# VectorE's order in the scan stage of a two-layer convolution block: two scans, then the next two products with B, and y added behind both spreads of B

## The chip, the cores and the metric

The kernel runs on one core of one Trainium2 chip. The metric is the device time of one execution in microseconds (us); lower is better. The core has five engines that run at the same time and wait for one another through semaphores: TensorE (PE, matmul), VectorE (DVE), ScalarE (ACT), GpSimd (POOL) and SyncE (SP, here only for DMAs). Each engine works off its own instruction list in order.

## The reference, cut to what matters

Layer 0 finds, for each pixel, its eight most similar neighbours and runs a small feed-forward net; the change does not touch it. Layer 1 is a selective scan over the 48 x 48 image in four directions, with 192 channels and 16 states each, for 4 images:

```
dlt = softplus(einsum(dlt, dt_proj_w) + dt_proj_b)
dA  = dlt * A_log                       # per channel and state
phi = exp(-cumsum(dA))
dbx = dlt * B * xs
h   = phi * cumsum(dbx / (phi + 1e-12))
y   = einsum('bkdln,bknl->bkdl', h, C) + Ds
... four directions summed, layer norm, gate, two convolutions, squeeze-and-excite
```

For each position, channel and state n, the kernel computes a guard g = sigmoid(...), the term v = g * (dlt * x) * B, the recurrence h = a * h + v with the decay a = exp(-dlt * A), and then y = sum over n of h * C.

## The kernel before

Each of the 4 images goes through one loop body. In the scan stage the 192 channels of four directions are cut into 6 sequences (QS) of 128 rows and 2304 positions. Each sequence is cut in thirds of 768 positions (PC), so there are 18 runs (RUNS) r for each image; each run has 16 pieces, one for each state n. A piece is t = 16 r + n, a tile of 128 x 768 fp32. 288 pieces (PIECES) for each image, 1152 in the program. The first third of a sequence (here called i = 0) starts its scans from 0.0; the second and third (i = 1 and 2) start from CARRY, a column that ScalarE copied (L739).

One piece passes the engines like this (lines of the profile):

- ScalarE: `decay` (L727, exp) into a ring slot A, and `guard` (L741, sigmoid) into a ring slot G. The rings have 12 slots (RING); a decay waits until y of piece t-12 has been added, a guard until the product with C of piece t-12 is done. ScalarE goes in blocks of four: guards 0-3, decays 0-3, raw dt of the next run (L657), decays 4-7, the softplus of the next run (L669, L675, L678, L684), guards 4-11, decays 8-15, guards 12-15. Exp, sigmoid and ln each need a table load of their own (1.28 us).
- GpSimd: `guard_dlt_x` (L506) multiplies G by dlt * x; three pieces later (LEAD) `after_scan` (L521) multiplies h by C for the ten states of BY_POOL = 0, 1, 2, 3, 4, 7, 10, 11, 14, 15. So it runs gu(t), product(t-3), gu(t+1), ... It also does `cubic` (L488) behind gu(3), a step of the softplus, and dlt * x of the next run (L497).
- TensorE: `broadcast` (L1044) spreads a row of B over 128 partitions into one of two PSUM areas (V_BANK, by t's parity), as soon as the scan two pieces earlier has freed it; `add_y` (L1071) adds the product of piece t-3 (LAG) into the PSUM area of y; for the six states of BY_DVE = 5, 6, 8, 9, 12, 13 it spreads C too, into the single area C_BANK, and `dt_product` (L998) uses that area once a run, so the spread of C for state 12 waits until ScalarE has copied raw dt out of it (DT_USED).
- VectorE: `times_b` (L1393) multiplies G by the spread B in PSUM, the scan (L1407) runs the recurrence, and for the states of BY_DVE the product with C (L1417) is made there. Beside them stand, once a run, log1p behind state 2 (L1328), `y_run` of the previous run (L1361, L1364, L1368, L1371) and dlt (L1333) behind state 3, and the cumulative sum (L1343) behind state 4.

The order on each engine is written out by hand. SyncE fetches the rows of C for GpSimd by DMA from DRAM (L445) into a ring of six.

## Time and profile before

| what | value |
|---|---|
| time, median of 3 runs | 5194.95 us (5177.25 to 5195.29) |
| profiled execution, own time | 5184.79 us |
| its span, first to last instruction | 5182.9 us |
| mean granted TensorE clock | 0.939 |
| VectorE busy | 4418.9 us, 85% |
| GpSimd busy | 3814.7 us, 74% |
| TensorE busy | 3605.8 us, 70% |
| ScalarE busy | 3586.0 us, 69% |

The shares are means over the whole span. The page's 40 slices show four equal stretches, one for each image; in the scan part of each (some seven of ten slices) VectorE and GpSimd stand at 9, that is 90% or more, and between the scan parts VectorE is at 5 and GpSimd at 1 to 3. Rows with a busy engine do not say alone what ends a stretch; the timelines of the four engines, laid beside each other, do.

### The profile page before, as it was taken

What the parts mean: (1) busy time and instruction counts of PE and PEld (TensorE: products, weight loads), DVE (VectorE), ACT (ScalarE), POOL (GpSimd) and SP (SyncE); (2) the same over time, 40 slices, a digit from 0 to 9 for tenths busy, and PEclk for the clock granted to TensorE, in tenths of its full rate; (3) what the DMA queues carried; (4) which work ended last, traced back from release to release, by engine and by line L of the source; (5) the groups of instructions that cost most, each with busy time, mean ns of one, the idle gap of its engine ahead of it and who ended that gap; (6) DMA issues with size and microseconds to landing.
All of it is one profiled execution on the core that took longest, in us unless ns stands there. A gap on an engine that the chain in (4) does not pass through costs nothing.

```text
span 5182.9 us, 52105 instructions
## 1 busy us (share of the span) xinstructions
PE 3605.8 (70%) x12336; PEld 1733.1 (33%) x12336; DVE 4418.9 (85%) x3917; ACT 3586.0 (69%) x4592; POOL 3814.7 (74%) x2252
## 2 busy tenths in 40 slices
PE   7766666668776666666877666666688766666668
PEld 4322222224532222222453222222245322222224
DVE  5599999995559999999555999999955699999995
ACT  4588878872558888886245888888624588888862
POOL 2299999991329999999133999999913399999981
PEclk9899999999889999999988999999998899999999
DMA  0122222220012222222002222222100222222210
GB/s 26 38 85 78 75 77 75 77 68 9 8 42 82 79 74 77 75 77 66 9 8 52 73 83 71 81 72 80 61 14 4 56 72 80 73 80 71 83 58 7
DMA packets 121678, 307.58 MB, mean 59 GB/s; under 512 B 24644, under 2 KB 25412, under 8 KB 120356
## 3 DMA queue, kind: packets, MB, share of 16 engines
q1 hardware_dynamic: 120900, 300.40, 18.8%
q10 hardware_dynamic: 448, 3.54, 0.2%
q8 instruction: 114, 1.87, 0.2%
q14 instruction: 216, 1.77, 0.1%
HBM read 290.87 MB, written 5.90 MB: 57 GB/s over the span
## 4 chain that ended last, share of the span: by engine, by line
issue 31%; DVE 24%; PE 23%; ACT 16%; POOL 5%; DVEq 1%; ACTq 1%; DMA 0%; POOLq 0%; SPq 0%
DVE work L1407 11%; PE psum L854 9%; DVE psum L1393 7%; ACT work L741 5%; ACT work L727 4%; PE psum L1071 3%; POOL work L506 3%; PE psum L1116 2%; POOL work L521 2%; ACT L727 2%; PE psum L917 2%; PE psum L1044 2%; PE psum L901 2%; DVE work L1295 1%; ACT small L739 1%
## 5 line engine op out<-in xcount | busy, mean ns | idle before, releaser
L506 POOL TENSOR_TENSOR work<-work 128x768 f32<-128x768 f32 x1152 | 2076.5, 1819 | 50.2 <-ACT work L741 50.2
L1071 PE MATMUL psum<-work,packed_weights 128*128 128x512 f32 (+1 forms) x4608 | 1793.6, 514 | 152.1 <-DVE work L1364 37.1
L1044 PE MATMUL psum<-b_c_split_rows,state_selectors 96*128 96x512 bf16 x3168 | 808.5, 340 | 1195.7 <-DVE work L1407 1115.8
L521 POOL TENSOR_TENSOR work<-work,c_rows_spread 128x768 f32<-128x768 f32 x720 | 1314.5, 1826 | 184.7 <-DVE work L1407 184.6
L727 ACT ACTIVATE work<-work,neg_a 128x768 f32<-128x768 f32 x1152 | 1010.0, 926 | 618.8 <-PE psum L1071 602.2
L1407 DVE TENSOR_TENSOR_SCAN work<-work,small,psum 128x768 f32<-128x768 f32 x768 | 1388.4, 1808 | 43.9 <-DVE psum L1393 1.9
L741 ACT ACTIVATE work<-work,small,neg_a 128x768 f32<-128x768 f32 x1152 | 1147.9, 1023 | 24.1
L1071 PEld LDWEIGHTS psum<-work,packed_weights 128*128 128x128 f32 x4608 | 828.9, 200 | 919.4 <-issue 763.6
L1393 DVE TENSOR_TENSOR psum<-work,psum 128x768 f32<-128x768 f32 x1152 | 1083.6, 941 | 34.1 <-POOL work L506 26.6
L1044 PEld LDWEIGHTS psum<-b_c_split_rows,state_selectors 96*128 96x128 bf16 x3168 | 201.5, 99 | 1778.0 <-DVE work L1407 1552.0
L1407 DVE TENSOR_TENSOR_SCAN work<-work,psum 128x768 f32<-128x768 f32 x384 | 671.1, 1748 | 14.6 <-ACT work L727 8.9
L1417 DVE TENSOR_TENSOR work<-work,psum 128x768 f32<-128x768 f32 x432 | 407.6, 944 | 15.4 <-PE psum L1044 15.4
L467 POOL COPY work<-work 96x128 f32<-96x128 f32 x72 | 20.6, 286 | 456.1 <-DVE work L1220 456.1
L488 POOL TENSOR_TENSOR work<-work 128x768 f32<-128x768 f32 x72 | 130.1, 1807 | 242.7 <-ACT work L678 242.7
L1295 DVE SCALAR_TENSOR_TENSOR work<-work,packed_weights 128x2304 f32<-128x2304 f32 (+1 forms) x120 | 247.1, 2059 | 4.2
L480 POOL TENSOR_TENSOR work<-work 128x560 f32<-128x560 f32 x72 | 98.4, 1367 | 194.1 <-ACT work L591 193.9
L854 PE MATMUL psum<-work,packed_weights 96*96 96x384 f32 (+1 forms) x432 | 188.7, 606 | 55.0 <-ACT work L568 19.2
L727 ACT ACT_TABLE_LOAD x144 | 184.8, 1283 | 2.6
L741 ACT ACT_TABLE_LOAD x144 | 184.8, 1283 | 2.5
L854 PE MATMUL psum<-work,back_weights 128*128 128x384 f32 (+1 forms) x432 | 151.0, 513 | 20.8 <-DVE work L1455 20.8
L739 ACT ACTIVATE small<-work 128x1 f32<-128x1 f32 x768 | 143.4, 187 | 25.4 <-DVE work L1343 25.4
L497 POOL TENSOR_TENSOR work<-work,scan_input 128x768 f32<-128x768 f32 x72 | 136.9, 1901 | 12.8 <-DVE work L1333 12.8
(170 smaller groups left out, 3659.6 us busy)
## 6 DMA issues: line engine op xcount, KB each, us to landing
c_rows_spread<-c_rows SPq DMA_DIRECT2D x1440, 192.0 KB, 3.3
scan_input<-in_x SPq DMA_DIRECT2D x4, 864.0 KB, 6.6
b_c_split_rows<-work SPq DMA_DIRECT2D x24, 144.0 KB, 2.7
out<-work ACTq DMA_DIRECT2D x4, 864.0 KB, 4.9
b_c_split_rows<-work SPq DMA_DIRECT2D x24, 96.0 KB, 2.2
c_rows<-dt_and_c_rows SPq DMA_DIRECT2D x4, 384.0 KB, 3.8
b_c_split_rows<-work SPq DMA_DIRECT2D x24, 48.0 KB, 1.9
packed_weights<-in_pack SPq DMA_DIRECT2D x1, 1140.0 KB
```

The costliest lines, as they stand in the source:

```text
L506: nc.gpsimd.tensor_tensor(ring(G, t), ring(G, t), u(UX[r % 2], PC), ALU.mult)\
L521: nc.gpsimd.tensor_tensor(ring(A, t), ring(G, t), CR[:, k * PC:(k + 1) * PC], ALU.mult)\
L727: f(ring(A, t), u(DL[r % 2], PC), ACT.Exp, scale=NA[:, k:k + 1]).then_inc(a_ready.sem, 1)
L739: f(CARRY[:, m:m + 1], U[:, last:last + 1], ACT.Copy).then_inc(carried.sem, 1)
L741: f(ring(G, t), u(CS[r % 2], PC), ACT.Sigmoid, scale=NA[:, k:k + 1], bias=small(LNC, 128))\
L854: last = mm(PS[lo:lo + rows, c, 0:CH], lhs, rhs(c), start=(k == 0), stop=(k == len(lhs_rhs) - 1))
L1044: last = mm(PS[:, bank + c0 // 512, 0:cw], spread, PBC[:, 2 * which + s, at + c0:at + c0 + cw], start=True, stop=True)
L1071: last = mm(PS[:, Y_BANK + c0 // 512, 0:cw], ident, ring(A, t)[:, c0:c0 + cw], start=(n == 0), stop=(n == NSTATE - 1), skip_group_check=True)
L1295: v.scalar_tensor_tensor(out=image(acc), in0=src, scalar=wk, in1=image(acc), op0=ALU.mult, op1=ALU.add)\
L1393: v.tensor_tensor(vk, ring(G, t), vk, ALU.mult).then_inc(v_ready.sem, 1)
L1407: v.tensor_tensor_scan(hk, dk, wk, CARRY[:, n:n + 1] if i > 0 else 0.0, ALU.mult, ALU.add)\
L1417: v.tensor_tensor(ak, gk, two_banks(C_BANK), ALU.mult).then_inc(ch_dve.sem, 1)
```

## The change

On VectorE, the first 16 pieces of an image keep their order. From piece 16 on the pieces go in pairs (t even): scan t, scan t+1, product with B of t+2, the other work of t (`beside`), product with B of t+3, the other work of t+1. On TensorE the first 16 pieces keep their order too; then for each pair come the spread of B for t+2, the spread of C for state 12 where it is due, the spread of B for t+3, and only then y of t-3, the C work of t, y of t-2, the C work of t+1. ScalarE, GpSimd and SyncE keep their lists.

```diff
@@ TensorE
-                for t in range(PIECES):
...
-                    if dt_here and n == DT_USED:
-                        pe.wait_ge(dt_sb.sem, dt_sb.at(b, r + 3))
-                        broadcast(r, DT_USED, 1, C_BANK, c_full)
...
+                for t in range(NSTATE):
+                    c_for_used(t)
+                    next_b(t)
+                    if t >= LAG:
+                        add_y(t - LAG)
+                    next_c(t)
+                for t in range(NSTATE, PIECES, 2):
+                    next_b(t)
+                    c_for_used(t)
+                    next_b(t + 1)
+                    for k in (t, t + 1):
+                        add_y(k - LAG)
+                        next_c(k)
@@ VectorE
-                        v.tensor_tensor_scan(hk, dk, wk, CARRY[:, n:n + 1] if i > 0 else 0.0, ALU.mult, ALU.add)\
-                            .then_inc(scanned.sem, 1)
-                        if t + 1 < PIECES:
-                            times_b(t + 1)
...
+                for t in range(NSTATE):
+                    scan(t)
+                    times_b(t + 1)
+                    beside(t)
+                times_b(NSTATE + 1)
+                for t in range(NSTATE, PIECES, 2):
+                    scan(t)
+                    scan(t + 1)
+                    if t + 2 < PIECES:
+                        times_b(t + 2)
+                    beside(t)
+                    if t + 3 < PIECES:
+                        times_b(t + 3)
+                    beside(t + 1)
```

`scan`, `beside`, `c_for_used`, `next_b` and `next_c` hold the statements of the old loop bodies unchanged. In the changed kernel the scan is L1428, the product with B L1416, log1p L1351, y_run L1384, dlt L1356, the cumulative sum L1366, the product with C L1440.

First place: VectorE, states 3 and 4 of a run with carry; `guard_dlt_x` is GpSimd's product that the product with B needs. Before, from the scan of state 3 on:

```order
L1407 SCALAR_TENSOR_TENSOR work<-work,small,psum 128x768 [waits state_saved]
L1391 REGISTER_ALU
L1393 TENSOR_TENSOR psum<-work,psum 128x768 [waits b_in_psum,guard_dlt_x]
L1361 TENSOR_TENSOR work<-scan_input,psum 128x768 [waits y_run_out,y_added]
L1333 SCALAR_TENSOR_TENSOR work<-work,psum 128x768 [waits softplus_log1p]
L1405 REGISTER_ALU [waits decay,scan_term]
L1407 SCALAR_TENSOR_TENSOR work<-work,small,psum 128x768 [waits state_saved]
L1391 REGISTER_ALU
L1393 TENSOR_TENSOR psum<-work,psum 128x768 [waits b_in_psum,guard_dlt_x]
```

And now, from the scan of state 3 on:

```order
L1428 SCALAR_TENSOR_TENSOR work<-work,small,psum 128x768 [waits state_saved]
L1414 REGISTER_ALU
L1416 TENSOR_TENSOR psum<-work,psum 128x768 [waits b_in_psum,guard_dlt_x]
L1351 SCALAR_TENSOR_TENSOR psum<-psum,work 128x768 [waits softplus_ln,softplus_cubic]
L1414 REGISTER_ALU
L1416 TENSOR_TENSOR psum<-work,psum 128x768 [waits b_in_psum,guard_dlt_x]
L1384 TENSOR_TENSOR work<-scan_input,psum 128x768 [waits y_run_out,y_added]
L1356 SCALAR_TENSOR_TENSOR work<-work,psum 128x768 [waits softplus_log1p]
L1426 REGISTER_ALU [waits decay,scan_term]
L1428 SCALAR_TENSOR_TENSOR work<-work,small,psum 128x768 [waits state_saved]
```

The first product with B in each fence is that of state 4, the second that of state 5. Before, state 5's stood behind y_run, dlt and the scan of state 4; now it stands ahead of all three. log1p, which stood ahead of the scan of state 3, now stands between the two products.

Second place: TensorE at states 14 and 15 of a run. `c_h_gpsimd` and `c_h_vector` are the products with C. Before, from the spread of B behind the scan of state 14 on:

```order
L1087 REGISTER_ALU [waits c_h_vector]
L1044 MATMUL psum<-b_c_split_rows,state_selectors 128x512 [waits scanned]
L1044 MATMUL psum<-b_c_split_rows,state_selectors 128x256
L1064 REGISTER_ALU
L1071 MATMUL psum<-work,packed_weights 128x512 [waits c_h_gpsimd]
L1071 MATMUL psum<-work,packed_weights 128x256
L1087 REGISTER_ALU
L1044 MATMUL psum<-b_c_split_rows,state_selectors 128x512 [waits scanned]
L1044 MATMUL psum<-b_c_split_rows,state_selectors 128x256
L1071 MATMUL psum<-work,packed_weights 128x512 [waits c_h_vector]
L1071 MATMUL psum<-work,packed_weights 128x256
```

And now:

```order
L1094 REGISTER_ALU [waits c_h_vector]
L1044 MATMUL psum<-b_c_split_rows,state_selectors 128x512 [waits scanned]
L1044 MATMUL psum<-b_c_split_rows,state_selectors 128x256
L1094 REGISTER_ALU
L1044 MATMUL psum<-b_c_split_rows,state_selectors 128x512 [waits scanned]
L1044 MATMUL psum<-b_c_split_rows,state_selectors 128x256
L1064 REGISTER_ALU
L1071 MATMUL psum<-work,packed_weights 128x512 [waits c_h_gpsimd]
L1071 MATMUL psum<-work,packed_weights 128x256
L1071 MATMUL psum<-work,packed_weights 128x512 [waits c_h_vector]
L1071 MATMUL psum<-work,packed_weights 128x256
```

The first L1071 is y of piece t-3, here of state 11. It stood behind the scan of state 14 and now stands behind the scan of state 15; the decay of state 7 of the next run waits for it.

## Rows read from the trace of the kernel before

**Rows 1.** Page, part 1: busy time, share and instructions of each engine.
```profile
PE 3605.8 (70%) x12336; PEld 1733.1 (33%) x12336; DVE 4418.9 (85%) x3917; ACT 3586.0 (69%) x4592; POOL 3814.7 (74%) x2252
```

**Rows 2.** Page, part 5: groups; after the bar busy, mean, idle before, releaser.
```profile
L521 POOL TENSOR_TENSOR work<-work,c_rows_spread 128x768 f32<-128x768 f32 x720 | 1314.5, 1826 | 184.7 <-DVE work L1407 184.6
...
L727 ACT ACTIVATE work<-work,neg_a 128x768 f32<-128x768 f32 x1152 | 1010.0, 926 | 618.8 <-PE psum L1071 602.2
...
L1393 DVE TENSOR_TENSOR psum<-work,psum 128x768 f32<-128x768 f32 x1152 | 1083.6, 941 | 34.1 <-POOL work L506 26.6
```

**Rows 3.** Timeline of VectorE: start, length, line, operation; idle in brackets.
```profile
620.39 1.80 DVE L1343 TENSOR_TENSOR_SCAN work<-work,psum 128x768 f32<-128x768 f32 x1
622.11 1.79 DVE L1407 TENSOR_TENSOR_SCAN work<-work,small,psum 128x768 f32<-128x768 f32 x1
...
658.39 0.94 DVE L1393 TENSOR_TENSOR psum<-work,psum 128x768 f32<-128x768 f32 x1
659.45 1.81 DVE L1407 TENSOR_TENSOR_SCAN work<-work,small,psum 128x768 f32<-128x768 f32 x1
...
667.77 0.94 DVE L1393 TENSOR_TENSOR psum<-work,psum 128x768 f32<-128x768 f32 x1
668.62 1.46 DVE L1361 TENSOR_TENSOR work<-scan_input,psum 128x768 f32<-128x768 f32 x1
670.00 0.93 DVE L1333 SCALAR_TENSOR_TENSOR work<-work,psum 128x768 f32<-128x768 f32 x1
670.86 1.80 DVE L1407 TENSOR_TENSOR_SCAN work<-work,small,psum 128x768 f32<-128x768 f32 x1
...
704.04 1.81 DVE L1407 TENSOR_TENSOR_SCAN work<-work,small,psum 128x768 f32<-128x768 f32 x1
...
709.53 1.75 DVE L1407 TENSOR_TENSOR_SCAN work<-work,psum 128x768 f32<-128x768 f32 x1
711.20 0.94 DVE L1393 TENSOR_TENSOR psum<-work,psum 128x768 f32<-128x768 f32 x1
712.18 1.75 DVE L1407 TENSOR_TENSOR_SCAN work<-work,psum 128x768 f32<-128x768 f32 x1
```

**Rows 4.** Timeline of TensorE, around the end of a run and behind y_run.
```profile
705.91 0.50 PE L1044 MATMUL psum<-b_c_split_rows,state_selectors 96*128 96x512 bf16 x2 [1.64 <-DVE work L1407]
706.25 1.46 PE L1071 MATMUL psum<-work,packed_weights 128*128 128x512 f32 x4
...
722.34 2.90 PE L1071 MATMUL psum<-work,packed_weights 128*128 128x512 f32 x4 [1.83 <-DVE work L1361]
```

**Rows 5.** Timeline of ScalarE in the same stretch.
```profile
707.74 0.94 ACT L727 ACTIVATE work<-work,neg_a 128x768 f32<-128x768 f32 x1 [2.50 <-PE psum L1071]
...
714.88 7.46 ACT L741 ACTIVATE work<-work,small,neg_a 128x768 f32<-128x768 f32 x8
```

**Rows 6.** Timeline of GpSimd in the same stretch.
```profile
705.93 1.81 POOL L521 TENSOR_TENSOR work<-work,c_rows_spread 128x768 f32<-128x768 f32 x1 [1.76 <-DVE work L1407]
...
716.57 1.83 POOL L506 TENSOR_TENSOR work<-work 128x768 f32<-128x768 f32 x1
...
720.12 1.83 POOL L506 TENSOR_TENSOR work<-work 128x768 f32<-128x768 f32 x1
```

**Rows 7.** Timeline of VectorE, the fifth product with B of that run.
```profile
724.64 0.94 DVE L1393 TENSOR_TENSOR psum<-work,psum 128x768 f32<-128x768 f32 x1
```

**Rows 8.** Timeline of ScalarE: last decay before guards, and the next raw dt.
```profile
682.19 0.94 ACT L727 ACTIVATE work<-work,neg_a 128x768 f32<-128x768 f32 x1 [2.50 <-PE psum L1071]
...
696.54 0.88 ACT L657 ACTIVATE work<-psum,packed_weights 128x768 f32<-128x768 f32 x1
...
734.19 0.94 ACT L727 ACTIVATE work<-work,neg_a 128x768 f32<-128x768 f32 x1 [2.44 <-PE psum L1071]
...
750.27 0.88 ACT L657 ACTIVATE work<-psum,packed_weights 128x768 f32<-128x768 f32 x1
```

**Rows 9.** Timeline of VectorE: the product with C that waits for it.
```profile
751.74 0.95 DVE L1417 TENSOR_TENSOR work<-work,psum 128x768 f32<-128x768 f32 x1 [0.53 <-PE psum L1044]
```

More of the change, by code:

```diff
@@ new lines, in scan @@
+                def scan(t):
+                    r, n = divmod(t, NSTATE)
+                    q, i = divmod(r, 3)
+                    gk, ak, vk = ring(G, t), ring(A, t), two_banks(V_BANK[t % 2])
+                    dve.wait_ge(v_ready.sem, v_ready.at(b, t + 1))
+                    dve.wait_ge(a_ready.sem, a_ready.at(b, t + 1))
+                    if i > 0:
+                        dve.wait_ge(*saved(b, t - NSTATE))
+                    hk, dk, wk = (gk[:, ::-1], ak[:, ::-1], vk[:, ::-1]) if q % 2 else (gk, ak, vk)
+                    v.tensor_tensor_scan(hk, dk, wk, CARRY[:, n:n + 1] if i > 0 else 0.0, ALU.mult, ALU.add)\
+                        .then_inc(scanned.sem, 1)
@@ new lines, in beside @@
+                def beside(t):
+                    r, n = divmod(t, NSTATE)
+                    if n == Y_AT and r >= 1:
+                        y_run(r - 1)
+                    if n in BY_DVE:
+                        dve.wait_ge(scanned.sem, scanned.at(b, t + 1))
+                        dve.wait_ge(c_full.sem, c_full.at(b, by_dve(t) + 1))
+                        v.tensor_tensor(ring(A, t), ring(G, t), two_banks(C_BANK), ALU.mult).then_inc(ch_dve.sem, 1)
+                    if t == REST_AT:
+                        split_rest(2, XP_BANK[2])
+                    if t == REST_LO_AT:
+                        split_lo(2)
+                    if r + 1 < RUNS and n == slot(r, FIRST_LOG1P_AT, LOG1P_AT):
+                        log1p(r + 1)
+                    if r + 1 < RUNS and n == slot(r, FIRST_DLT_AT, DLT_AT):
+                        dlt(r + 1)
+                    if r + 1 < RUNS and n == slot(r, FIRST_CUMSUM_AT, CUMSUM_AT):
+                        cumsum(r + 1)
```

38 lines of the change are left out of this document (8 added, 30 removed).

## The prediction, made before the changed kernel was timed

> **What bounds the kernel now.** I read the page's parts 1 and 2 first. VectorE is the busiest engine, GpSimd next [rows 1], and both are near full in the scan stage alone; the change touches nothing else. Then the groups, for what stands before each: VectorE's product with B waited 34.1 us in 1152 instructions, while GpSimd's product with C waited 184.7 us for the scans and ScalarE's decays 602.2 us for y on TensorE [rows 2]. So VectorE sets the pace, and the two others follow it with little to spare: over 72 runs GpSimd has 184.7/72 = 2.6 us of idle in a run. Last the timelines of the four engines over one run, laid beside each other [rows 3 to 9]. A time "T+x" below is counted from the start of a run's scan of state 0, which in the run shown is 709.53 [rows 3].
>
> VectorE's prices are distances from start to start [rows 3]. Scan to the next instruction: 1.73 us (1.72 from 620.39 to 622.11, a scan behind a scan; up to 0.01 more elsewhere), and 1.67 in a third without carry (709.53 to 711.20). Product with B to an instruction that does not need it: 0.85 (667.77 to 668.62). log1p, dlt, product with C: 0.86 (670.00 to 670.86). y_run: 1.38. Cumulative sum: 1.72. But a product with B to the scan that needs it costs 1.06 with carry (658.39 to 659.45) and 0.98 without (711.20 to 712.18).
>
> **What the order removes.** In the states 0, 1, 7, 10, 11, 14 and 15 nothing stands between the product with B and its scan. That is 7 places in a run, each 0.21 us (or 0.13) over the plain 0.85: 1.47 us in a run with carry, 0.9 in one without. In the new order each product has a scan or another product behind it, so all of it goes. Weighted over the thirds, 1.3 us a run; over the 68 runs in pairs, 86 us. This is the whole gain.
>
> **What comes late: the product with B of state 5.** In the new list this product stands ahead of y_run, dlt and scan 4. It is reached after scans 0 to 3, products with B of 2, 3 and 4, and log1p: 4 x 1.73 + 3 x 0.85 + 0.86 = T+10.3. Before it was reached at T+15.1 [rows 7], and its input, GpSimd's product of state 5, began at T+10.6 and ended 1.83 later, at T+12.4 [rows 6]. It had 2.7 us in hand; it now is wanted 4.8 us earlier. Can GpSimd be earlier? Two chains lead to it.
>
> (a) GpSimd alone. It runs without a gap from its product with C of state 14 (705.93, released by scan 14's end) to state 5's product (720.12): 14.19 us of work in between [rows 6]. Between scan 14's start and T there are now two scans and two products with B, 5.16 us, so scan 14 ends at T-5.16+1.81 = T-3.35, and 0.08 later GpSimd starts (705.93 behind 704.04+1.81). State 5's product then starts at T+10.9 and ends at T+12.75: 2.4 us late.
>
> (b) Through TensorE and ScalarE. The decay of state 7 of the next run waits for y of state 11, which now waits behind the spread that follows scan 15. Scan 15 starts at T-3.43 and ends at T-1.62; the spread starts 0.06 later (705.91 behind 705.85), y starts 0.34 after it and takes 1.46 [rows 4]; ScalarE goes on 0.03 later, at T+0.3. From there to the end of the guard of state 4 it needed 707.74 to 714.88 plus one guard, 7.14 + 0.93 (7.46/8) = 8.1 us, with a copied carry 0.2 more [rows 5]: T+8.5. Before, that guard was there at T+6.3 and GpSimd took it at T+7.0. Now GpSimd takes it at T+8.55, state 5's product starts 3.55 later (716.57 to 720.12) and ends at T+13.95 [rows 6]. VectorE goes on at T+14.0 instead of T+10.3: 3.65 us late.
>
> (b) is the later and holds both. Nothing in the rest of the run gives this back: y_run, dlt and scan 4 stand behind the waiting product, and scan 14 and 15 of the same run, from which both chains start, move with them. So each run pays 3.65 us (0.2 more where the third has no carry, since its scans alone are quicker there).
>
> The Trainium skill speaks for this reading of the list: "TensorE: Matmul & The Clock Gate", in its "Engine queue depths" paragraph, calls the queue of VectorE strict first in, first out; the row order above fits that. If instructions could pass the waiting one, y_run and dlt, 2.2 us, would fill part of the gap.
>
> **What comes late: C for state 12.** TensorE can spread it only once ScalarE has copied raw dt, a chain that starts at the decay of state 15, behind y of state 3. y of state 3 now waits for the spread behind scan 7, not scan 6. From scan 7's end: 0.06 + 0.34 + 1.46 + 0.03 = 1.9 us to the decay; from there to the end of the copy 750.27 + 0.88 - 734.19 = 17.0 us, or 696.54 + 0.88 - 682.19 = 15.2 in the third i = 2, which saves no carry [rows 8]; and 0.6 to the product with C (751.15 to 751.74) [rows 9]. That is 19.5 us, or 17.7. VectorE has between scan 7's end and this product six scans, seven products with B and three with C: 6 x 1.73 + 7 x 0.85 + 3 x 0.86 - 0.08 = 18.8 (18.5 without carry). Late: 0.6 us for i = 1, 1.0 for i = 0, nothing for i = 2. The second spread of B and y of state 9 queue behind this wait, so the C of state 13 comes 0.3 late as well. Before, i = 0 waited 0.53 here [rows 9], and i = 1 and 2 not.
>
> Other edits at nothing: the spread of B for t+3 starts at scan t+1's end and takes 0.5 [rows 4]; the product of t+2 covers it with 0.77. C of state 9 is ready 0.1 us ahead. The spread at half clock would take some 0.5 longer and show 0.3; see below.
>
> **The sum.** Per run: i = 0: -0.9 + 3.9 + 1.3 - 0.5 = +3.8; i = 1: -1.5 + 3.65 + 0.9 = +3.1; i = 2: -1.5 + 3.65 = +2.2. For each image: run 0 is as before; run 1 starts from the old order, about +0.7; runs 2 to 15 are five, four and five of the thirds, 19.0 + 12.4 + 11.0 = 42.4; run 16 has no raw dt to wait for, +2.2; run 17 has no softplus beside it, so only (a) without its cubic counts, 1.5 late against 1.5 gained, 0. Together 45.3 x 4 = 181 us. 5184.8 + 181 = 5366 us, and with a few us for slower clock behind y_run (next paragraph) I take 5370. The profiled execution lies 10 us under the median of the runs shown and inside their spread, so I shift nothing.
>
> **TensorE's clock.** After the short idle before y of state 0, which waits for y_run (1.83 us), the row shows 2.90 us for what took 1.46 [rows 4], the 1.2 GHz level instead of 2.4. In the new order y_run starts at T+14.85 and ends at T+16.3, while TensorE has nothing from T+10.6 on: 5.7 us idle. It will restart slow. If it is back within the 3 us or so that the row spans, nothing shows; if it lasts until state 5's C, the product with C comes 0.8 us late, and spreads of B that stay slow add 0.3 each pair. From nothing to 1.2 us a run, 0 to 70 us; I take near nothing, since y of state 1 follows some 5 us later.
> The Trainium skill, "Perfetto Trace Analysis", section "Matmul Optimizations", asks for matmuls back to back in batches, since the clock follows use; the new order does batch two spreads and two additions. By it the clock would rise and this paragraph's cost be nothing or less; the idle behind y_run speaks against it.
>
> **The rivals.**
> 1. Only (a) holds. ScalarE's chain had 0.7 us in hand before (guard at T+6.3, taken at T+7.0); if y of state 11 or the softplus comes earlier than I add up, the wait is 2.4 us and not 3.65: -1.25 x 4 x 15 = -75 us, 5290. For it: a matmul's end is modelled. Against: each link has its row. 20%.
> 2. The slow clock lasts. 1.0 us in 60 runs on top of 5366: 5430. For it: 2.90 us at half the idle. 18%.
> 3. Faster. The place is again the product with B of state 5: if GpSimd's product is there by T+10.3, VectorE runs through and only the 86 us of removed waits count, perhaps less 20 for C of state 12: 5100 to 5120. That asks GpSimd to end it 2.1 us before it did at T+12.4, with its list unchanged; from that point on the sign turns. For it: VectorE is the busiest engine and its waits go; GpSimd's spans are rough. Against: 14.19 us without a gap [rows 6]. 8%.
> The skill's same page, section "Optimization Strategy", would have it so: find the gaps of the most contended engine and close them. By it rival 3 is the expectation.
> 4. The waits and the gain nearly cancel, because the waits are half of my size: 5180 to 5210. 5%.
>
> My forecast has 49%. The range: 5240 holds rival 1 with room below, 5440 rival 2; rival 3 and 4 and some of the tails are left out. What a measurement of this kernel can tell from no change is about 0.5%, 26 us. Slower by more than that: 87%; within it 5%; faster 8%.
>
> **What would show it.** In the new profile: product with B (L1416) with idle before it near 60 x 3.65 = 220 us, ended by GpSimd's L506, against 26.6; nearly all of it at one place in a run, between log1p and y_run. The start-to-start of product with B and scan never over 0.86. GpSimd's L521 waits more, not less. The product with C (L1440) waits 40 to 50 us for TensorE, at states 12 and 13 of thirds 0 and 1. TensorE idle of 5 us and more before y of state 0, and a matmul there at the slow level. The guard of state 4 ending 8.5 us after scan 0's start. Wrong it would be if the idle before L1416 stayed under 50 us, or if VectorE's scan behind a scan took much over 1.73.

## The result, and the profile after

The changed kernel takes 5509.06 us (median of 4 runs, 5500.66 to 5514.81), the kernel before 5194.65 us in the same comparison: a ratio of 1.061, 95% interval 1.0594 to 1.0626. It is 314 us slower; the forecast was 5370 us (a sum of +181 us on the profiled execution, and a few more for the clock), range 5240 to 5440. The direction and the place of the largest loss came out as forecast; the size did not.

The page of the changed kernel, parts 1, 2 and 5 (the groups that answer to [rows 1, 2]; behind the bar: busy us, mean ns of one, idle before and what ended it):

```profile
PE 3957.9 (72%) x12336; PEld 1922.3 (35%) x12336; DVE 4405.4 (80%) x3917; ACT 3593.3 (65%) x4592; POOL 3820.9 (69%) x2252
...
PEclk8888888889888888888978888888898888888889
...
L1071 PE MATMUL psum<-work,packed_weights 128*128 128x512 f32 (+1 forms) x4608 | 2074.7, 590 | 411.7 <-DVE work L1387 131.3
...
L727 ACT ACTIVATE work<-work,neg_a 128x768 f32<-128x768 f32 x1152 | 1017.4, 927 | 950.4 <-PE psum L1071 933.7
...
L521 POOL TENSOR_TENSOR work<-work,c_rows_spread 128x768 f32<-128x768 f32 x720 | 1311.9, 1822 | 261.3 <-DVE work L1428 261.2
...
L1428 DVE TENSOR_TENSOR_SCAN work<-work,small,psum 128x768 f32<-128x768 f32 x768 | 1348.6, 1798 | 0.1
L1416 DVE TENSOR_TENSOR psum<-work,psum 128x768 f32<-128x768 f32 x1152 | 1080.1, 950 | 334.7 <-POOL work L506 297.3
...
L1440 DVE TENSOR_TENSOR work<-work,psum 128x768 f32<-128x768 f32 x432 | 409.0, 947 | 107.4 <-PE psum L1044 106.6
```

To be seen there: VectorE's product with B (L1416) now stands idle 334.7 us, where it stood 34.1 [rows 2], and 297.3 of it is ended by GpSimd; the product with C (L1440) stands idle 107.4 us, before 15.4; the scans, which stood idle 58.5 us before (43.9 with carry, 14.6 without), stand 9.9 us. VectorE's busy time fell by 13.5 us. The four differences, +300.6 + 92.0 - 48.6 - 13.5 = +330.5 us, are the growth of the span (5513.0 - 5182.9 = 330.1 us). So the loss is in three waits of VectorE: for GpSimd before the product with B, and for TensorE before the product with B and before the product with C. Below them, TensorE's additions of y grew from 1793.6 to 2074.7 us for the same 4608 instructions, and the mean granted clock fell from 0.939 to 0.849.

Two runs in the changed kernel's trace. The first begins with the scan at 754.86 (a third without carry), the second at 814.50 (with carry). VectorE (start, length, operation, idle before in brackets; "x2" are two instructions in one row):

```profile
754.86 3.39 DVE L1428 TENSOR_TENSOR_SCAN work<-work,psum 128x768 f32<-128x768 f32 x2
758.50 1.83 DVE L1416 TENSOR_TENSOR psum<-work,psum 128x768 f32<-128x768 f32 x2 [0.25 <-PE psum L1044]
760.24 3.39 DVE L1428 TENSOR_TENSOR_SCAN work<-work,psum 128x768 f32<-128x768 f32 x2
766.01 0.96 DVE L1416 TENSOR_TENSOR psum<-work,psum 128x768 f32<-128x768 f32 x1 [2.38 <-POOL work L506]
766.88 0.96 DVE L1351 SCALAR_TENSOR_TENSOR psum<-psum,work 128x768 f32<-128x768 f32 x1
769.56 0.96 DVE L1416 TENSOR_TENSOR psum<-work,psum 128x768 f32<-128x768 f32 x1 [1.72 <-POOL work L506]
770.43 1.46 DVE L1384 TENSOR_TENSOR work<-scan_input,psum 128x768 f32<-128x768 f32 x1
...
780.17 0.96 DVE L1440 TENSOR_TENSOR work<-work,psum 128x768 f32<-128x768 f32 x1 [0.69 <-PE psum L1044]
...
805.13 0.95 DVE L1440 TENSOR_TENSOR work<-work,psum 128x768 f32<-128x768 f32 x1 [2.19 <-PE psum L1044]
806.00 0.95 DVE L1416 TENSOR_TENSOR psum<-work,psum 128x768 f32<-128x768 f32 x1
808.61 0.95 DVE L1440 TENSOR_TENSOR work<-work,psum 128x768 f32<-128x768 f32 x1 [1.65 <-PE psum L1044]
...
814.50 3.51 DVE L1428 TENSOR_TENSOR_SCAN work<-work,small,psum 128x768 f32<-128x768 f32 x2
...
824.97 0.96 DVE L1416 TENSOR_TENSOR psum<-work,psum 128x768 f32<-128x768 f32 x1 [1.83 <-POOL work L506]
825.84 0.96 DVE L1351 SCALAR_TENSOR_TENSOR psum<-psum,work 128x768 f32<-128x768 f32 x1
828.50 0.96 DVE L1416 TENSOR_TENSOR psum<-work,psum 128x768 f32<-128x768 f32 x1 [1.70 <-POOL work L506]
...
853.46 0.95 DVE L1440 TENSOR_TENSOR work<-work,psum 128x768 f32<-128x768 f32 x1 [1.32 <-PE psum L1044]
```

TensorE in the same two runs (L1071 adds y, x4 is one piece, x8 two; L1044 spreads B or C):

```profile
753.63 4.44 PE L1071 MATMUL psum<-work,packed_weights 128*128 128x512 f32 x8
...
772.03 2.90 PE L1071 MATMUL psum<-work,packed_weights 128*128 128x512 f32 x4 [5.60 <-DVE work L1384]
...
776.72 2.77 PE L1071 MATMUL psum<-work,packed_weights 128*128 128x512 f32 x4
...
784.82 2.73 PE L1071 MATMUL psum<-work,packed_weights 128*128 128x512 f32 x4
...
804.60 0.82 PE L1044 MATMUL psum<-b_c_split_rows,state_selectors 96*128 96x512 bf16 x4 [3.60 <-ACT work L657]
805.26 2.67 PE L1071 MATMUL psum<-work,packed_weights 128*128 128x512 f32 x4
...
813.26 2.75 PE L1071 MATMUL psum<-work,packed_weights 128*128 128x512 f32 x8
...
850.17 2.77 PE L1071 MATMUL psum<-work,packed_weights 128*128 128x512 f32 x4
```

ScalarE: the decay of state 7 and the guards behind it, in both runs (in the second, the copy row stands ahead of the guard):

```profile
755.92 0.94 ACT L727 ACTIVATE work<-work,neg_a 128x768 f32<-128x768 f32 x1 [5.02 <-PE psum L1071]
...
763.06 7.46 ACT L741 ACTIVATE work<-work,small,neg_a 128x768 f32<-128x768 f32 x8
...
814.76 0.94 ACT L727 ACTIVATE work<-work,neg_a 128x768 f32<-128x768 f32 x1 [3.76 <-PE psum L1071]
...
822.01 1.03 ACT L741 ACTIVATE work<-work,small,neg_a 128x768 f32<-128x768 f32 x1
```

The second run is the forecast's run to about a tenth of a microsecond. The decay goes on at T+0.26 (forecast T+0.3), the guard of state 4 starts at T+7.51 and ends 1.03 later (forecast end T+8.5), the product with B of state 4 waits 1.83 us and that of state 5 again 1.70: 3.5 us of idle. State 5's product starts at T+14.0, where the forecast had it (3.65 us behind T+10.3). The forecast is off in where the wait shows: half of it at state 4, ahead of log1p, half at state 5, and not nearly all between log1p and y_run. In the first run two additions that took 2.75 us (x8) take 4.44; the decay goes on at T+1.06, and state 4's product waits 2.38 us. At the other end of that run y of state 3 takes 2.73 us (784.82) instead of 1.46, raw dt comes late, TensorE stands 3.60 us and then takes 2.67 us for the next addition, so that the products with C of 12 and 13 wait 2.19 and 1.65 us, where 1.0 and 0.3 were forecast.

These rows show two more waits that the sum has at nothing. The product with C of state 5 waits 0.69 us (780.17) behind y of state 1, which takes 2.77 us (776.72); that of state 9 waits 1.32 us (853.46) behind y of state 5, which takes 2.77 us too (850.17). Counted in the trace over all 68 runs in pairs, by the state of the product with C, the 107.4 us are 30.0 at state 5, 38.2 at state 9, 20.5 at state 12 and 18.7 at state 13. The additions go with them one for one: the product of state 9 waits in 31 of the 68 runs, and they are the 31 in which y of state 5 took over 2 us in place of 1.46; that of state 5 waits in 38, all of them among the 40 with a slow y of state 1; that of state 13 waits in 11, the 11 with a slow y of state 9.

### The profile page after: what moved, and what is told of

Read it like the earlier page. It is cut to its first block, busy times and chain, and to the rows that moved or that the text cites. A ratio compares the mean times of both kernels' runs of the same rounds, so it can differ in the third digit from the quotient of the medians.

```text
span 5513.0 us, 52105 instructions
## 1 busy us (share of the span) xinstructions
PE 3957.9 (72%) x12336; PEld 1922.3 (35%) x12336; DVE 4405.4 (80%) x3917; ACT 3593.3 (65%) x4592; POOL 3820.9 (69%) x2252
## 4 chain that ended last, share of the span: by engine, by line
issue 27%; PE 24%; POOL 22%; DVE 19%; ACT 6%; DVEq 1%; POOLq 0%; ACTq 0%; DMA 0%; SPq 0%
POOL work L506 14%; DVE work L1428 10%; PE psum L854 9%; POOL work L521 8%; PE psum L1071 5%; DVE psum L1416 3%; PE psum L1044 2%; PE psum L1139 2%; ACT work L741 2%; PE psum L917 2%; DVE work L1318 1%; PE psum L901 1%; DVE work L1356 1%; POOL work L497 1%; PE psum L936 1%
## 5 line engine op out<-in xcount | busy, mean ns | idle before, releaser
L1071 PE MATMUL psum<-work,packed_weights 128*128 128x512 f32 (+1 forms) x4608 | 2074.7, 590 | 411.7 <-DVE work L1387 131.3
L1044 PE MATMUL psum<-b_c_split_rows,state_selectors 96*128 96x512 bf16 x3168 | 873.5, 366 | 916.6 <-DVE work L1428 841.5
L1071 PEld LDWEIGHTS psum<-work,packed_weights 128*128 128x128 f32 x4608 | 981.9, 232 | 1343.7 <-issue 856.3
L1428 DVE TENSOR_TENSOR_SCAN work<-work,small,psum 128x768 f32<-128x768 f32 x768 | 1348.6, 1798 | 0.1
L1416 DVE TENSOR_TENSOR psum<-work,psum 128x768 f32<-128x768 f32 x1152 | 1080.1, 950 | 334.7 <-POOL work L506 297.3
L1044 PEld LDWEIGHTS psum<-b_c_split_rows,state_selectors 96*128 96x128 bf16 x3168 | 233.0, 104 | 1493.4 <-DVE work L1428 1247.8
L1428 DVE TENSOR_TENSOR_SCAN work<-work,psum 128x768 f32<-128x768 f32 x384 | 654.3, 1739 | 9.8 <-ACT work L727 8.9
L1440 DVE TENSOR_TENSOR work<-work,psum 128x768 f32<-128x768 f32 x432 | 409.0, 947 | 107.4 <-PE psum L1044 106.6
```

The lines of the kernel that those rows point to most:

```text
L1044: last = mm(PS[:, bank + c0 // 512, 0:cw], spread, PBC[:, 2 * which + s, at + c0:at + c0 + cw], start=True, stop=True)
L1071: last = mm(PS[:, Y_BANK + c0 // 512, 0:cw], ident, ring(A, t)[:, c0:c0 + cw], start=(n == 0), stop=(n == NSTATE - 1), skip_group_check=True)
L1416: v.tensor_tensor(vk, ring(G, t), vk, ALU.mult).then_inc(v_ready.sem, 1)
L1428: v.tensor_tensor_scan(hk, dk, wk, CARRY[:, n:n + 1] if i > 0 else 0.0, ALU.mult, ALU.add)\
L1440: v.tensor_tensor(ring(A, t), ring(G, t), two_banks(C_BANK), ALU.mult).then_inc(ch_dve.sem, 1)
```

## The experiments

All are edits of the changed kernel unless something else is said; each compares with the kernel before in 7 or 10 of its own runs (its medians lay between 5188 and 5193 us). "First" means ahead of the second spread of B of a pair.

### One half of the change at a time

VectorE in the new order, TensorE in the old:

```diff
-                for t in range(NSTATE, PIECES, 2):
-                    next_b(t)
-                    c_for_used(t)
-                    next_b(t + 1)
-                    for k in (t, t + 1):
-                        add_y(k - LAG)
-                        next_c(k)
+                for t in range(PIECES):
+                    c_for_used(t)
+                    next_b(t)
+                    if t >= LAG:
+                        add_y(t - LAG)
+                    next_c(t)
```

> VectorE in the new order (two scans, two products with B), TensorE in the old one (y of t-3 and the C work of t ahead of the second spread of B). Theory 1, chains of waits: y of states 3 and 11 comes a scan earlier than in the changed kernel, so the guard chain falls back to GpSimd's own (2.4 us late in a run, not 4.1) and C of state 12 is in time; but the second spread of B now stands behind C work that waits for VectorE (states 4, 6, 8, 12: about 0.9 us each, 3.5 us a run). Sum -1.3 + 2.4 + 3.5 = +4.6 us in 66 runs: about 5490 us, with the idle before the product with B ended by TensorE in part. Rival, all of the loss is TensorE's late y: then this kernel is no slower than before, 5100 to 5200 us.

Measured: 5607.47 us, ratio 1.0805 (1.0777 to 1.0833). The rival is out: VectorE's order alone is slower than both. Theory 1 has the places, and undershoots by some 120 us. Its product with B waits for TensorE and for GpSimd:

```profile
L1409 DVE TENSOR_TENSOR psum<-work,psum 128x768 f32<-128x768 f32 x1152 | 1081.7, 952 | 520.7 <-PE psum L1044 329.3
```

and in a run's timeline on VectorE both kinds are seen, the spread of B for state 7 behind C work (0.99 us, forecast 0.9), and GpSimd's two (0.39 and 1.72 us, together 2.1; forecast 2.4):

```profile
718.24 0.96 DVE L1409 TENSOR_TENSOR psum<-work,psum 128x768 f32<-128x768 f32 x1 [0.39 <-POOL work L506]
...
721.78 0.96 DVE L1409 TENSOR_TENSOR psum<-work,psum 128x768 f32<-128x768 f32 x1 [1.72 <-POOL work L506]
...
731.91 0.96 DVE L1409 TENSOR_TENSOR psum<-work,psum 128x768 f32<-128x768 f32 x1 [0.99 <-PE psum L1044]
```

TensorE in the new order, VectorE in the old:

```diff
-                for t in range(NSTATE, PIECES, 2):
-                    scan(t)
-                    scan(t + 1)
-                    if t + 2 < PIECES:
-                        times_b(t + 2)
-                    beside(t)
-                    if t + 3 < PIECES:
-                        times_b(t + 3)
-                    beside(t + 1)
+                for t in range(PIECES):
+                    scan(t)
+                    if t + 1 < PIECES:
+                        times_b(t + 1)
+                    beside(t)
```

> VectorE in the old order, TensorE in the new one (y behind both spreads of B). Theory 1: GpSimd's product of state 5 is in time again (it is wanted at T+15.1), so no wait before the product with B; but C of 5, 9 and 13 now waits for the spread behind the next scan and for an addition, 1.5 us each, y_run 1 us, and C of 12 up to 2.5 us in two thirds of the runs: 5500 to 5660 us, the idle being before the products with C. Rival, the loss of the changed kernel is VectorE's order alone: within 1% of before, 5180 to 5230 us.

Measured: 6047.20 us, ratio 1.1644 (1.161 to 1.1678). The direction is that of theory 1, the size is beyond its range. VectorE's product with C stands idle 680.3 us:

```profile
L1440 DVE TENSOR_TENSOR work<-work,psum 128x768 f32<-128x768 f32 x432 | 410.9, 951 | 680.3 <-PE psum L1044 680.3
```

Most of it is at the states that the expectation names (207.4 us at state 5, 93.5 at 9, 158.0 at 12, 196.1 at 13). What it had wrong: "no wait before the product with B". That product waits 111.6 us for GpSimd, 92.4 of it at state 4, whose chain through TensorE starts later as well.

So each half alone is slower than both together; but the new order of TensorE is what two of the three costly waits hang on, as the next runs show.

### The two chains behind y

On TensorE, y of state 11 first, in the pair of states 14 and 15 only (in the other two runs `(6,)` and `(6, 14)` stand for `(14,)`):

```diff
                 for t in range(NSTATE, PIECES, 2):
+                    early = t % NSTATE in (14,)
                     next_b(t)
+                    if early:
+                        add_y(t - LAG)
                     c_for_used(t)
                     next_b(t + 1)
                     for k in (t, t + 1):
-                        add_y(k - LAG)
+                        if not (early and k == t):
+                            add_y(k - LAG)
                         next_c(k)
```

> The changed kernel, but on TensorE y of state 11 stands ahead of the second spread of B in the pair of states 14 and 15 (the spread behind scan 15). Theory 1, chain (b) through TensorE and ScalarE is the later one: the guard of state 4 comes 1.7 us earlier and GpSimd's own chain (a) is left, 2.4 us instead of 4.1: 90 to 110 us faster than the changed kernel, about 5410 us. Rival, GpSimd's own chain holds it: no change, 5500 us.

Measured: 5369.36 us, ratio 1.0347 (1.032 to 1.0373); 140 us faster than the changed kernel, 30 us more than the upper end of the expectation. The rival is out: chain (b), through TensorE and ScalarE, is the later one. What is left is GpSimd's own chain (a). In a run's timeline on VectorE (scan of state 0 at 409.95):

```profile
419.18 0.96 DVE L1420 TENSOR_TENSOR psum<-work,psum 128x768 f32<-128x768 f32 x1 [0.81 <-POOL work L506]
...
422.72 0.96 DVE L1420 TENSOR_TENSOR psum<-work,psum 128x768 f32<-128x768 f32 x1 [1.71 <-POOL work L506]
```

0.81 + 1.71 = 2.5 us, the 2.4 us that the forecast gave to (a) alone. The 140 us are more than the 75 us of its rival 1. The wait for GpSimd fell from 297.3 to 169.9 us, by 127: this is about the 75 us between the two chains at full clock and the 54 us by which slow additions delay chain (b) (see below under half clock). The product with C waits 43 us less, at a clock of 0.878 for 0.849.

y of state 3 first, in the pair of states 6 and 7:

> The changed kernel, but on TensorE y of state 3 stands ahead of the second spread of B in the pair of states 6 and 7. Theory 1: the chain to raw dt starts 1.7 us earlier, so the products with C of 12 and 13 hardly wait: of the 107 us of idle before them some 20 to 40 are left (state 5's), 60 to 80 us faster than the changed kernel, about 5435 us. Rival: these waits come from matmuls at half clock, not from where y of state 3 stands; then the product with C still waits over 80 us and the time stays within 20 us of 5509.

Measured: 5476.86 us, ratio 1.0543 (1.0525 to 1.0561); 32 us faster. The idle before the product with C fell from 107.4 to 54.7 us; more was left than the 20 to 40 expected, and the gain is half of the 60 to 80 us. The rival (over 80 us of idle, under 20 us of gain) is out. By state, nothing at all is left at 12 and 13: where y of state 3 stands is the cause there. What is left is 24.3 us at state 5 and 30.4 at state 9, the waits behind slow additions; the expectation had overlooked those at state 9.

Both first:

> The changed kernel, but on TensorE y of t-3 stands ahead of the second spread of B in the pairs of states 6-7 and 14-15 alone. With y of state 11 alone first it took 5369 us, with y of state 3 alone first 5477 us, against 5509. Theory 1, two chains at two places of a run that do not meet: the gains of 140 and 32 us add up, 5320 to 5350 us, with less slow clock behind C of 12 perhaps a little more; GpSimd's own chain (2.4 us a run, 150 us) is what is left. Rival, the two gains are one and the same (each shifts the other's chain): 5365 us or more.

Measured: 5352.57 us, ratio 1.0333 (1.0305 to 1.0361); 156 us faster than the changed kernel, against 140 + 32 = 172. The gains add up but for 16 us, and the time is 3 us outside the expected range; its interval reaches into it. The two chains are separate for the most part.

### Where the product with B of state 5 stands

```diff
                     beside(t)
+                    if t % NSTATE == 2:
+                        beside(t + 1)
                     if t + 3 < PIECES:
                         times_b(t + 3)
-                    beside(t + 1)
+                    if t % NSTATE != 2:
+                        beside(t + 1)
```

> The changed kernel with one instruction moved on VectorE: the product with B of state 5 stands behind y_run and dlt instead of ahead of them. Theory 1: of the 4.1 us of waits for GpSimd in a run only that of state 4's product (about 2.2) is left, y_run is reached 2.6 us earlier, TensorE's idle before y of state 0 shrinks from 5.7 to about 4 us: 100 to 150 us faster than the changed kernel, 5360 to 5410 us. Rival, TensorE's half clock is the cause and the place of this product costs nothing: 5480 us or more.

Measured: 5405.70 us, ratio 1.0423 (1.0395 to 1.0452); 103 us faster, at the low end of the expectation. Its product with B waits 190.3 us for GpSimd, not 297.3, a difference of 107 us: y_run and dlt now run in the time in which VectorE stood. State 5's product hardly waits any more (3.3 us in all, 118.0 before); state 4's waits as it did (158.3 us, 155.8 before).

### Half clock

TensorE's additions grew by 281 us of busy time, and the forecast had set this aside. Two runs raise TensorE's activity without changing what is computed. In the first, TensorE spreads B of state 5 nine times over, inside its longest idle:

```diff
-                    for c0, cw in PC_CUTS:
+                    for _ in range(9 if which == 0 and n == 5 and r >= 1 else 1):
+                        for c0, cw in PC_CUTS:
...
```

> The changed kernel, but TensorE spreads B of state 5 nine times over (same result, 3 us of work at full clock in place of 0.5) in each run but the first, ahead of y of state 15 and so inside its idle of 5.7 us before y of state 0. Clock theory (130 us or more of the loss over my forecast are matmuls at the 1.2 GHz level that follow this idle): the mean granted clock rises from 0.849 towards 0.9, the 0.7 us wait before the product with C of state 5 goes, the guard chain ends 1.5 us earlier where it now has a slow addition: 60 to 130 us faster, 5380 to 5450 us. Rival, order alone: TensorE's extra work is hidden and nothing changes (5500 us), or it delays y_run and the time rises to 5550 us.

Measured: 5535.40 us, ratio 1.0667 (1.0644 to 1.0691); 26 us slower. The clock rose to 0.876, and the wait for GpSimd did not move:

```profile
L1417 DVE TENSOR_TENSOR psum<-work,psum 128x768 f32<-128x768 f32 x1152 | 1083.5, 951 | 364.3 <-POOL work L506 300.9
```

300.9 us against 297.3. The extra work did reach its aim: y of state 0 takes 2.04 us on average, 2.85 in the changed kernel. But y of state 11, which chain (b) goes through, is as slow as before (2.37 us on average, 2.21 before). So the long idle before y of state 0, the only place at which the forecast had looked for half clock, is not where the guard chain gets its slow additions; the clock theory in this form falls.

In the second, the first spread of every pair is made three times over (`3 if which == 0 and n % 2 == 0 and r >= 1 else 1` in the same loop).

> The changed kernel, but the first of the two spreads of B in each pair is made three times over (same result; 0.7 us more of work at full clock, which fits into the 1.2 us in which TensorE waits for the next scan). Clock theory (what the loss has beyond my forecast, some 140 us, is additions and spreads at the 1.2 GHz level all over the run): the mean granted clock rises from 0.849 to 0.92 or more, the idle before the products falls by over 100 us, 5360 to 5420 us. Rival, order alone: the clock rises and the time stays at 5500 us, or the extra work gets in the way and it rises.

Measured: 5500.00 us, ratio 1.0602 (1.0578 to 1.0625); 9 us faster, which the runs hardly tell from nothing. The expectation of 90 to 150 us is missed. But here the clock rose to 0.900, the additions fell from 2074.7 to 1856.7 us, and the wait for GpSimd from 297.3 to 270.2:

```profile
L1072 PE MATMUL psum<-work,packed_weights 128*128 128x512 f32 (+1 forms) x4608 | 1856.7, 537 | 414.2 <-DVE work L1388 133.3
...
L1417 DVE TENSOR_TENSOR psum<-work,psum 128x768 f32<-128x768 f32 x1152 | 1078.3, 951 | 334.5 <-POOL work L506 270.2
...
L1441 DVE TENSOR_TENSOR work<-work,psum 128x768 f32<-128x768 f32 x432 | 408.8, 946 | 91.2 <-PE psum L1045 90.1
```

Laid out by run, over runs 2 to 16 of the first image: in the changed kernel the decay of state 7 goes on at T+0.26 in three, and at T+0.78 to T+1.62 in twelve; with the tripled spread it goes on at T+0.26 in twelve and late in three. Over the 64 runs 2 to 17 of all four images it is late in 50 in the changed kernel, by 54 us together, and in 16 here, by 18 us; each time those are the runs in which y of state 11 took longer than 1.46 us. So half-clock additions do lengthen chain (b), by up to 1.36 us in a run.

The two waits that stand behind slow additions went with them: at the states 5 and 9 the product with C waits 3.6 us in all, 68.2 in the changed kernel. What the better clock gave back there and in chain (b) was spent again at two other places. At the states 12 and 13 the product with C waits 87.5 us for 39.2: VectorE, no longer held up at state 9, stands longer before the C of state 12, which comes no earlier, and y of state 9 was slow in 31 runs, not 11. And the idle before the product with B that GpSimd does not end is 64.3 us (334.5 - 270.2) for 37.4 (334.7 - 297.3), with 44.4 us of it at state 6 (7.4 in the changed kernel), whose spread is one of those made three times. The run shows the slow additions and what they cost at the states 5 and 9 and in chain (b); it doesn't show what the kernel would take with the clock up and nothing in its way. That stays open.

### Orders that keep what the change wanted

Pairs, but in every pair y of t-3 first, and the product with B of state 5 behind y_run and dlt:

```diff
                 for t in range(NSTATE, PIECES, 2):
                     next_b(t)
+                    add_y(t - LAG)
                     c_for_used(t)
                     next_b(t + 1)
-                    for k in (t, t + 1):
-                        add_y(k - LAG)
-                        next_c(k)
+                    next_c(t)
+                    add_y(t + 1 - LAG)
+                    next_c(t + 1)
```

> Pairs on VectorE with the product with B of state 5 behind y_run and dlt; on TensorE in every pair y of t-3 ahead of the second spread of B, and the C work of t ahead of y of t-2. Theory 1: both chains through ScalarE start as early as before, TensorE idles some 3 us before y of state 0; left is the wait of the product with B of state 4 for GpSimd alone, 0.6 to 2 us a run, against 1.3 us gained: 5140 to 5250 us, about as before. Rival, pairs are bad in themselves (spread of B seen, slow clock from the longer pauses): 5300 us or more.

Measured: 5164.24 us, ratio 0.9949 (0.993 to 0.9968): 345 us faster than the changed kernel, and by its interval a little faster than before. Pairs are not bad in themselves. Left is a wait of 88.7 us for GpSimd, 53.9 of it at state 4.

Pairs everywhere but in the states 2 to 5, which keep the old order on both engines, and y of t-3 first on TensorE, as in the run above. VectorE's part of the edit:

```diff
                 for t in range(NSTATE, PIECES, 2):
+                    n = t % NSTATE
+                    if n in (2, 4):
+                        for k in (t, t + 1):
+                            scan(k)
+                            times_b(k + 1)
+                            beside(k)
+                        if n == 4:
+                            times_b(t + 3)
+                        continue
                     scan(t)
                     scan(t + 1)
...
-                    if t + 3 < PIECES:
+                    if n > 0 and t + 3 < PIECES:
                         times_b(t + 3)
```

> As the kernel before for the states 2 to 5 (scan, product with B, other work, one after another), pairs for states 0-1 and 6 to 15, and on TensorE y of t-3 ahead of the second spread of B. Theory 1: products with B of 4 and 5 are wanted as late as before, so GpSimd is in time; six of the seven bare places are closed, 1.1 us a run: 5110 to 5150 us, 1 to 1.5% faster than before. Rival, pairs are bad in themselves: slower than before.

Measured: 5125.31 us, ratio 0.9865 (0.9848 to 0.9883), inside the expectation.

The same, with the product with B of state 3 ahead of the scan of state 2 (the condition `n > 0` goes, and in the old-order part `times_b` is left out behind state 2):

> As the kernel with pairs everywhere but in states 2 to 5, with the product with B of state 3 moved ahead of the scan of state 2, so that the seventh bare place is closed as well. Theory 1: 0.2 us a run less, 14 us: 5100 to 5120 us, if GpSimd's product of state 3 (ends at about T+3.9) is there by T+4.3. Rival, it is late: 5125 to 5160 us with waits for GpSimd.

Measured: 5111.59 us, ratio 0.9852 (0.9826 to 0.9878), 14 us under the run above, as expected; the two intervals overlap. It is the fastest of all, 1.5% faster than the kernel before and 7.2% faster than the change. Its lines:

```profile
L521 POOL TENSOR_TENSOR work<-work,c_rows_spread 128x768 f32<-128x768 f32 x720 | 1312.6, 1823 | 108.5 <-DVE work L1433 107.2
...
L1421 DVE TENSOR_TENSOR psum<-work,psum 128x768 f32<-128x768 f32 x1152 | 1073.1, 947 | 58.9 <-POOL work L506 41.6
...
L1445 DVE TENSOR_TENSOR work<-work,psum 128x768 f32<-128x768 f32 x432 | 407.9, 944 | 5.8 <-PE psum L1044 5.8
```

Here all seven places are closed and little new waiting has come, so the gain can be read by itself: the scans stand idle 10.4 us, 58.5 before, and VectorE's busy time is 4379.3 us, 4418.9 before, together 88 us. The product with B waits 58.9 us and the product with C 5.8; GpSimd's own idle before its products with C is down to 108.5 us from 184.7 [rows 2], 1.5 us a run.

Last, VectorE as in the run with 5125.31 us, but y of t-3 behind both spreads again in its pairs, six of the eight in a run (`single` is true in the two pairs of the states 2 to 5, which keep the old order); against that run:

```diff
                     next_b(t)
-                    add_y(t - LAG)
                     if single:
+                        add_y(t - LAG)
                         next_c(t)
                     c_for_used(t)
                     next_b(t + 1)
                     if not single:
+                        add_y(t - LAG)
                         next_c(t)
```

> The same VectorE order as the kernel with pairs everywhere but in states 2 to 5, but on TensorE y of t-3 behind both spreads in those pairs, as in the change. Theory 1: both chains through ScalarE start 1.7 us later; state 5's product is wanted only at T+15, so that chain about fits, but C of 12 waits 0.6 to 1.5 us in two thirds of the runs and slower clock follows: 5170 to 5280 us, 50 to 150 us slower than with y first. Rival, TensorE's order does not matter once VectorE wants the product of state 5 late: 5125 us.

Measured: 5445.86 us, ratio 1.0495 (1.0472 to 1.0517). One addition moved behind one spread, six times in a run, costs 321 us; 50 to 150 were expected. Half of it is at the products with C of 12 and 13:

```profile
L1071 PE MATMUL psum<-work,packed_weights 128*128 128x512 f32 (+1 forms) x4608 | 2079.9, 590 | 230.7 <-DVE work L1393 65.7
...
L1446 DVE TENSOR_TENSOR work<-work,psum 128x768 f32<-128x768 f32 x432 | 409.4, 948 | 157.2 <-PE psum L1044 156.0
...
681.34 0.95 DVE L1446 TENSOR_TENSOR work<-work,psum 128x768 f32<-128x768 f32 x1 [1.90 <-PE psum L1044]
...
685.18 0.95 DVE L1446 TENSOR_TENSOR work<-work,psum 128x768 f32<-128x768 f32 x1 [2.01 <-PE psum L1044]
```

1.90 and 2.01 us in one run, 157.2 us in all against 4.6 us with y first (that run's page). The product with B waits 170.2 us against 50.0; 83.3 us are at state 4 for GpSimd (7.4 with y first), a wait to which the expectation, which looked at state 5's product alone, gave no price. The additions stand at 2079.9 us of busy time; with y first they stand at 1821.9. Between these two kernels the clock goes from 0.926 to 0.846, with the same instructions on every engine. When y of t-3 stands first it runs in the time in which TensorE would wait for the next scan; behind both spreads it leaves a pause there (1.2 us in the changed kernel). How much of the 321 us is the later start of the two chains and how much the lower clock, the run does not separate.

## Why the prediction was wrong, point by point

**Right: the mechanism and the place of the largest part.** Chain (b) from scan 15 through TensorE's y of state 11 and ScalarE's guard of state 4 to GpSimd, and the product with B of state 5 ahead of y_run, dlt and scan 4, are the largest part of the loss, 271 of the 393 us of new waits. In the runs at full clock each link is where the forecast put it (T+0.26 for T+0.3, state 5's product at T+14.0). (b) is later than (a): with y of state 11 first the wait for GpSimd falls by 127 us, and 2.5 us of wait is left in a run where 2.4 was forecast. The fixed order behind the waiting product costs what it was said to (103 us back when y_run and dlt pass it). The forecast had the wait at one place, state 5; it is at two, 155.8 us at state 4 and 118.0 at state 5. This did not change its sum, but state 4's wait is what the expectations of two of the runs left out.

**Right: the gain, and rival 3's test.** The forecast has 86 us (its own prices and runs give 88). With all seven places closed and few new waits it is 88 us by VectorE's idle and busy time, and the two best kernels are 67 to 81 us faster than before. In the changed kernel itself only 48.6 us of the scans' idle and 13.5 us of busy time went, 62 us. The rest is hidden by the waits: a product that need not wait starts 0.09 us before the end of the instruction ahead of it (667.77 + 0.94 against 668.62 in [rows 3]), one that waits does not, and some 320 more products waited. That is about 25 us, and it belongs to the price of the waits.

**Wrong: the term for half clock.** The forecast took "near nothing" for it, and looked for it at one place, behind y_run, with 0 to 70 us as bounds. That is the step that failed. The forecast's 181 us are 267 us of new waits less 86 us gained; 34 of the 267 are the product with C (4 x (5 x 0.8 + 5 x 0.9)) and 233 the product with B. The profile has 92.0 and 300.6, 126 us more:

- 38 us are GpSimd (270.7 us more than before, against 233). Slow additions delay chain (b) in 50 of 64 runs, by 54 us together; at full clock the forecast's price was thus rather too high than too low.
- 30 us are spreads of B that come late (37.4 us now, 7.5 before), most of it at the states 2 and 14, and there only in runs in which an addition of the pair before was slow.
- 58 us are the product with C, and none of it is at the states 12 and 13, which the forecast had priced: they wait 28.7 us more than before, against 34. It is state 5, 25 us more (the forecast named this wait, 0.8 us a run, and took near nothing), and state 9, 38 us, for which the forecast said that its C is ready 0.1 us ahead. It is, when y of state 5 takes 1.46 us; in 31 runs of 68 that addition was slow, and the 0.1 us in hand was gone.

So each of these overruns stands behind additions at the 1.2 GHz level, and the run with the first spread three times over shows that this is more than a coincidence: with the clock up to 0.900 the waits at the states 5 and 9 fell from 68.2 to 3.6 us and the delay of chain (b) from 54 to 18 us. That the whole 126 us would go with the clock is argued, not shown, since the same run lost time elsewhere. Rival 2 had the cause (a slow clock that lasts), but tied it to the idle behind y_run and to state 5's C, and at 5430 us it was 79 us short. The run with nine spreads shows that the tie was wrong.

What makes the clock fall more often is known in part. The order on TensorE is what did it: between the last run and the one with 5125 us only the place of one addition in a pair differs, and the clock is 0.846 for 0.926. The forecast gave no term to the pauses of 1.2 us between the two spreads of a pair; pauses as long stood in the old order (1.64 us in [rows 4]), but with an addition between one and the next. That these pauses are the reason fits both runs and is not shown by itself. The Trainium skill, "Perfetto Trace Analysis", section "Matmul Optimizations", asks for matmuls in batches, because the engine scales its power with its use. The forecast read this as speaking for a higher clock under the new order. The trace does not agree with that reading: the batched order has the granted clock at 0.849 for 0.939.

**How the terms add up.** Forecast: 267 - 86 = 181 us. Measured by the profiles: 393 us of idle before the two products and some 25 us of lost overlap, less 88 us gained, 330 us. The miss of 149 us is all on the side of the waits.

**The two expectations furthest off** lacked the same two things, the clock and state 4's wait: with y behind both spreads and VectorE's order otherwise good, 321 us for 50 to 150; and TensorE alone, 6047 us for 5500 to 5660, with the clock at 0.803.

## What to carry to other kernels

Before an in-order engine's waits are closed by regrouping its work, write down for each input of the regrouped instructions when it is there and when it is now wanted; one that had 2.7 us in hand and is wanted 4.8 us earlier costs more than all the small gaps that go. An instruction that looks idle-filling (here an addition between two spreads) can be what starts two other engines' chains, and where it stands can decide TensorE's clock: change the order on the engine that is to gain, and leave such an instruction where it is. Where a change alters TensorE's pauses everywhere, a forecast needs a term for the clock that runs over all of them, not over the longest. And an input that is ready 0.1 us ahead is not in time once an instruction before it can take twice as long.

## What the runs showed of the hardware

- The same matmul instructions took 1821.9 us of additions at a mean granted clock of 0.926 and 2079.9 us at 0.846, with only the place of one addition changed, in six of the eight pairs of a run. In the changed kernel the longest idle, 5.6 us before y of state 0, was not what decided the time: filling 3 us of it raised the clock from 0.849 to 0.876, and the time by 26 us.
- Two scans back to back take 3.51 us in one row with carry and 3.39 without, and show no gap, though the second has waits of its own, which had been met by then.
- Additions that fall across a change of the clock show lengths between the two levels (4.44 us for two, where 2.75 is full clock and 5.33 was the longest in the changed kernel).
- A product on VectorE that waits loses more than the idle time in the profile: it no longer overlaps the end of the instruction ahead of it, 0.09 us each for these tiles.
